# Last evictions ahead of a scale cut by banks, and shorter reduction chains, in a fused convolution kernel

### What is the reference?

```python
def dense(x, w1..w4, w6, H):                  # x: 16 x 32 x 32 x 32, float32
    x1 = relu(conv2d(x, w1, b1, 2, 2))        # 3x3, dilation 2
    x2 = relu(conv2d(cat(x, x1), w2, b2, 2, 2))
    x3 = relu(conv2d(cat(x, x1, x2), w3, b3, 2, 2))
    x4 = relu(conv2d(cat(x, x1, x2, x3), w4, b4, 2, 2))
    fea = relu(cat(x, x1, x2, x3, x4))
    fea = einsum('ij,bcjk,lk->bcil', H, fea, H)
    return conv2d(fea, w6, b6, 1, 1) + x

def fake_quant(x):                            # 4 bits, one scale per tensor
    scale = max(max(abs(x)) / 7, 1e-8)
    return clip(round(x / scale), -8, 7) * scale

def quantised(x, w1, w2, w3):                 # 32 -> 192 -> 192 -> 32 planes
    o = relu(conv(fake_quant(x), fake_quant(w1)))                         # 1x1
    o = relu(conv(fake_quant(o), fake_quant(w2), padding=1, groups=192))  # depthwise 3x3
    return conv(fake_quant(o), fake_quant(w3)) + x                        # 1x1
```

### What was edited?

The last tile that VectorE and the last that ScalarE take of the last depthwise pair are evicted in halves, bank by bank; the first half waits for a semaphore `c2_ahead` that the matmul at the end of turn 9 of 0 to 11 raises. Partial maxima (`accum_out`) go to columns beside the folded tile, in 16 bits, so that one reduction takes both, where two took them. For the scale of the first quantised convolution, the columns of `keep.mx` up to the last image but one are reduced to `keep.most` ahead of the last image's transposition back; TensorE turns this column and the last image's column into one row of 256, which is reduced at once. The last image's transposition and its `stage3` are done in two halves, with `stage3` writing to a bank of `sums_ps`. One filler matmul goes between the two scale steps of c1, and three ahead of the last `stage3`.

```diff
+            def turn_s1_last():
+
+                dve.wait_ge(s1_done, PAIRS - 1 + (2 + GRANT))
+                dve.wait_ge(s3_done, 2 * PAIRS - 1 + (GRANT - 1))
+                for half in range(2):
+                    o = slice(C // 2 * half, C // 2 * (half + 1))
+                    nc.vector.transpose(
+                        Zt[:, 1, :].rearrange("p (o l) -> p o l", l=S)[:, o],
+                        mixed(PAIRS - 1, 1).rearrange("p j (g o) -> p o g j", o=C)[:, o]).then_inc(zt_done, 1)
+
             def turn_back(p, u):
...
                     St[:, u].rearrange("p (l i) -> p l i", i=C),
-                    banks(p, u)[:, 2 + u, 0:PX // 4].rearrange("p (o l) -> p l o", o=C)).then_inc(st_done, 1)
+                    (sums_ps if is_before_last(p) else mix_ps)[:, 2 + u, 0:PX // 4].rearrange("p (o l) -> p l o", o=C))\
+                    .then_inc(st_done, 1)
...
                     largest(p - 1, *before)
-                    turn_s1(p, 1)
+                    turn_s1_last()
                     largest_last(0)
+                    dve.wait_ge(mx_done, GRANT + PAIRS)
+                    nc.vector.tensor_reduce(keep.most[:], keep.mx[:, 0:PAIRS], AX.X, ALU.max).then_inc(keep.most_ready, 1)
                     turn_back(p, 1)
...
+            def stage3_last():
+
+                zt = Zt[:, 1, :].rearrange("p (o q l) -> p q o l", q=4, o=C)
+                for half in range(2):
+                    pe.wait_ge(zt_done, 2 * PAIRS + (half + GRANT))
+                    for q in range(4):
+                        last = nc.tensor.matmul(
+                            sums_ps[32 * q:32 * q + 32, 3, NP * half:NP * half + NP], hr[:],
+                            zt[:, q, C // 2 * half:C // 2 * (half + 1)], start=True, stop=True,
+                            skip_group_check=True)
+                last.then_inc(s3_done, 1)
+
             def idle(count):
...
                     pe.wait_ge(st_done, p * 2 + (1 + GRANT))
-                    idle(5)
-                    stage3(p, 1)
+                    idle(2)
+                    stage3_last()
                     idle(2)
...
         Iq = I[:].bitcast(BF16)
-        c1_peak = sb("c1_peak", [NP, len(C1_DVE) + 1])
+        c1_tree = sb("c1_tree", [NP, TREE + len(C1_DVE)], F16)
         c1_most = sb("c1_most", [NP, 2, PX], F16)
-        c2_peak = sb("c2_peak", [NP, 3])
+        c2_tree = sb("c2_tree", [NP, HALF // 2 + 3], F16)
         edge = sb("edge", [NP, 2])
...
             for b in (0, 2):
-                act.wait_ge(c2_done, (NG - 1) * NB + (b + 1))
                 for h in range(2):
+                    if b == 2 and h == 0:
+                        act.wait_ge(c2_ahead, 1)
+                    else:
+                        act.wait_ge(c2_done, (NG - 1) * NB + (b + 1))
                     at = slice(HALF * h, HALF * h + HALF)
...
                                          bias=keep.w2_bias[:, NG - 1:NG]).then_inc(c2_last, 1)
-                act.wait_ge(c2_last_dve, b // 2 + 1)
-                nc.scalar.activation(I[:, NG - 1, b + 1, 0:PX], I[:, NG - 1, b + 1, 0:PX], ACT.Relu).then_inc(c2_relu, 1)
-            act.wait_ge(c2_relu, 2)
+                for n, at in enumerate((slice(0, PX),) if b == 0 else (slice(0, HALF), slice(HALF, PX))):
+                    act.wait_ge(c2_last_dve, b // 2 + 1 + n)
+                    nc.scalar.activation(I[:, NG - 1, b + 1, at], I[:, NG - 1, b + 1, at], ACT.Relu).then_inc(c2_relu, 1)
+            act.wait_ge(c2_relu, 3)
...
                 dve.wait_ge(turned, n + 1)
-                nc.vector.tensor_reduce(top[0:1, n:n + 1], turned_ps[0:1, 0:NP], AX.X, ALU.max)\
+                nc.vector.tensor_reduce(top[0:1, n:n + 1], turned_ps[0:1, 0:NP if n else 2 * NP], AX.X, ALU.max)\
                     .then_inc(top_ready, 1)
...
             dve.wait_ge(keep.made, MADE)
-            dve.wait_ge(keep.mx_done, GRANT + PAIRS + 1)
-            nc.vector.tensor_reduce(stat[:, 0:1], keep.mx[:], AX.X, ALU.max).then_inc(stat_ready, 1)
             rescale(0, between=keep_w1_bias)
...
                 nc.vector.tensor_scalar(c1_tile(by_tile, n), c1_slot(ps, n), 0.0, 0.0, ALU.max, ALU.max,
-                                        accum_out=c1_peak[:, m:m + 1]).then_inc(c1_out_dve, 1)
+                                        accum_out=c1_tree[:, TREE + m:TREE + m + 1]).then_inc(c1_out_dve, 1)
             for i in range(since, len(C1_PAIRS)):
...
                                          in1=c1_most[:, 0, HALF:PX], op=ALU.max))
-            link(nc.vector.tensor_tensor(out=c1_most[:, 0, 0:HALF // 2], in0=c1_most[:, 1, 0:HALF // 2],
-                                         in1=c1_most[:, 1, HALF // 2:HALF], op=ALU.max))
-            link(nc.vector.tensor_reduce(c1_peak[:, len(C1_DVE):], c1_most[:, 0, 0:HALF // 2], AX.X, ALU.max))
-            nc.vector.tensor_reduce(stat[:, 1:2], c1_peak[:], AX.X, ALU.max).then_inc(stat_ready, 1)
+            link(nc.vector.tensor_tensor(out=c1_tree[:, 0:TREE], in0=c1_most[:, 1, 0:TREE],
+                                         in1=c1_most[:, 1, TREE:HALF], op=ALU.max))
+            nc.vector.tensor_reduce(stat[:, 1:2], c1_tree[:], AX.X, ALU.max).then_inc(stat_ready, 1)
             rescale(1)
...
-            def take_last(b):
-
-                dve.wait_ge(c2_done, (NG - 1) * NB + (b + 1))
-                nc.vector.tensor_scalar(I[:, NG - 1, b, 0:PX], ps[:, 2 * b:2 * b + 2].rearrange("p k n -> p (k n)"),
+            def take_first_last():
+
+                dve.wait_ge(c2_done, (NG - 1) * NB + 2)
+                nc.vector.tensor_scalar(I[:, NG - 1, 1, 0:PX], ps[:, 2:4].rearrange("p k n -> p (k n)"),
                                         keep.w2_bias[:, NG - 1:NG], 0.0, ALU.add, ALU.max,
-                                        accum_out=c2_peak[:, b // 2:b // 2 + 1]).then_inc(c2_last_dve, 1)
+                                        accum_out=c2_tree[:, HALF // 2:HALF // 2 + 1]).then_inc(c2_last_dve, 1)
+
+            def take_last(h):
+
+                if h == 0:
+                    dve.wait_ge(c2_ahead, 1)
+                else:
+                    dve.wait_ge(c2_done, NG * NB)
+                nc.vector.tensor_scalar(I[:, NG - 1, 3, HALF * h:HALF * h + HALF], ps[:, 6 + h],
+                                        keep.w2_bias[:, NG - 1:NG], 0.0, ALU.add, ALU.max,
+                                        accum_out=c2_tree[:, HALF // 2 + 1 + h:HALF // 2 + 2 + h])\
+                    .then_inc(c2_last_dve, 1)
...
                                                  in1=I[:, NG - 1, 2, HALF * h:HALF * h + HALF], op=ALU.max))
-                link(nc.vector.tensor_tensor(out=c2_most[:, 0, 0:HALF // 2], in0=most[:, 0:HALF // 2],
+                link(nc.vector.tensor_tensor(out=c2_tree[:, 0:HALF // 2], in0=most[:, 0:HALF // 2],
                                              in1=most[:, HALF // 2:HALF], op=ALU.max))
-                link(nc.vector.tensor_reduce(c2_peak[:, 2:3], c2_most[:, 0, 0:HALF // 2], AX.X, ALU.max))
...
             last_peaks(NG - 2)
+            take_first_last()
+            fold_first()
+            take_last(0)
             take_last(1)
-            fold_first()
-            take_last(3)
             fold_third()
-            dve.wait_ge(c2_last_dve, 2)
-            nc.vector.tensor_reduce(stat[:, 2:3], c2_peak[:], AX.X, ALU.max).then_inc(stat_ready, 1)
+            dve.wait_ge(c2_last_dve, 3)
+            nc.vector.tensor_reduce(stat[:, 2:3], c2_tree[:], AX.X, ALU.max).then_inc(stat_ready, 1)
             rescale(2)
...
-                pe.wait_ge(stat_ready, n + 1)
-                nc.tensor.transpose(turned_ps[0:1, 0:NP], stat[:, n:n + 1], ident[:]).then_inc(turned, 1)
+                if n:
+                    pe.wait_ge(stat_ready, n)
+                    nc.tensor.transpose(turned_ps[0:1, 0:NP], stat[:, n:n + 1], ident[:]).then_inc(turned, 1)
+                else:
+                    pe.wait_ge(keep.most_ready, 1)
+                    nc.tensor.transpose(turned_ps[0:1, 0:NP], keep.most[:], ident[:])
+                    pe.wait_ge(keep.mx_done, GRANT + PAIRS + 1)
+                    nc.tensor.transpose(turned_ps[0:1, NP:2 * NP], keep.mx[:, PAIRS:PAIRS + 1], ident[:])\
+                        .then_inc(turned, 1)
                 if between:
...
             keep_busy(2)
-            for links in range(LINKS + 1, LINKS + 5):
+            for links in range(LINKS + 1, LINKS + 4):
                 pe.wait_ge(chain, links)
...
                             last.then_inc(c2_half, 1)
+                    if n == C2_AHEAD and two and g == NG - 1:
+                        last.then_inc(c2_ahead, 1)
                 last.then_inc(c2_done, 2)
...
             keep_busy(2, 4)
-            pe.wait_ge(c2_last_dve, 2)
+            pe.wait_ge(c2_last_dve, 3)
             keep_busy(2, 4)
...
 C2_TURNS = {4: 2, 8: 6, 10: 8}
+
+C2_AHEAD = 9
 LINKS = 0
-C2_LINKS = LINKS + 11
+C2_LINKS = LINKS + 9
+TREE = HALF // 2
 C1_TILES = NG * NB
```

### What did one profiled run look like?

The page is one execution under the profiler, slowest core; times in us unless marked ns, Lnnn a source line. Parts: engine busy times, 40 slices in busy tenths (PEclk is TensorE's granted clock), DMA queues, the critical chain, the costliest instruction groups (busy, mean ns, idle before and its releaser), DMA issues.

```text
span 375.6 us, 7790 instructions
## 1 busy us (share of the span) xinstructions
PE 357.3 (95%) x2891; PEld 266.1 (71%) x2891; DVE 280.4 (75%) x528; ACT 234.6 (62%) x384; POOL 11.2 (3%) x15
## 2 busy tenths in 40 slices
PE   8979899999999999899999999999999898899984
PEld 7867877887697869687987888697876342466621
DVE  4857678847956894789479748946897699677886
ACT  5445849645953684278449545941886796277774
POOL 2000000020030000000000000000020000000000
PEclk9999999999999999999999999999999999999998
DMA  7747335224431533341345225132400000000006
GB/s 233 224 101 190 78 84 169 53 49 106 138 91 40 122 108 78 79 126 66 77 97 155 66 49 122 49 92 66 117 2 3 0 1 0 2 4 2 2 3 223
DMA packets 19630, 30.67 MB, mean 82 GB/s; under 512 B 4496, under 2 KB 11792, under 8 KB 19600
## 3 DMA queue, kind: packets, MB, share of 16 engines
q1 hardware_dynamic: 18960, 29.35, 29.4%
q10 hardware_dynamic: 640, 0.92, 1.1%
HBM read 10.86 MB, written 2.10 MB: 34 GB/s over the span
## 4 chain that ended last, share of the span: by engine, by line
PE 73%; DVE 11%; DMA 6%; ACT 3%; issue 3%; SPq 2%; ACTq 0%; DVEq 0%
PE sums_ps L774 22%; PE mix_ps L876 12%; PE ps L1424 9%; PE mix_ps L905 6%; DMA D<-D 5%; PE sums_ps L832 5%; PE mix_ps L880 4%; PE mix_ps L832 3%; PE ps L1383 3%; DVE part L504 2%; PE ps L1366 2%; DVE part L510 1%; PE mix_ps L816 1%; DVE D L495 1%; PE mix_ps L1006 1%
## 5 line engine op out<-in xcount | busy, mean ns | idle before, releaser
L774 PE MATMUL sums_ps<-D,w_hl 128*128 128x480 f32 (+1 forms) x504 | 118.1, 388 | 2.0 <-DMA D<-D 1.7
L774 PEld LDWEIGHTS sums_ps<-D,w_hl 128*128 128x128 f32 x504 | 93.2, 188 | 28.0 <-DMA D<-D 5.7
L876 PE MATMUL mix_ps<-mix_hl,F_hl 128*128 128x288 f32 x360 | 64.3, 296 | 1.0 <-ACT Y L398 1.0
L398 ACT ACTIVATE Y<-mix_ps 128x288 f32<-128x288 f32 x120 | 48.9, 410 | 21.6 <-PE mix_ps L880 9.7
L876 PEld LDWEIGHTS mix_ps<-mix_hl,F_hl 128*128 128x128 f32 x360 | 55.4, 190 | 2.8 <-ACT Y L398 1.6
L336 ACT ACTIVATE r<-sums_ps,bias_sb 64x512 f32<-64x512 f32 x28 | 19.1, 682 | 42.0 <-PE sums_ps L774 41.9
L504 DVE TENSOR_TENSOR part<-mix_ps,part 64x512 f32<-64x512 f32 x16 | 11.1, 693 | 36.4 <-PE mix_ps L832 36.1
L880 PE MATMUL mix_ps<-mix_hl,X 96*128 96x288 f32 x120 | 35.2, 298 | 0.0
L1424 PE MATMUL ps<-q_q,diag 64*64 64x512 bf16 x576 | 33.4, 388 | 0.6 <-DVE q_q L1223 0.6
L1092 ACT ACTIVATE q_I<-ps,w_bias 128x1024 f32 x20 | 21.2, 1110 | 15.8 <-PE ps L1424 15.8
L356 ACT ACTIVATE D<-part 64x512 fp32r<-64x512 f32 x16 | 10.7, 668 | 31.6 <-DVE part L510 31.6
(11 more groups left out here) (140 smaller groups left out, 483.7 us busy)
## 6 DMA issues: line engine op xcount, KB each, us to landing
D<-D SPq DMA_DIRECT2D x88, 112.0 KB, 2.3
x_own<-in_x_pads SPq DMA_DIRECT2D x16, 256.0 KB, 3.3
F<-r SPq DMA_DIRECT2D x64, 64.0 KB, 2.0
F<-in_x_mix SPq DMA_DIRECT2D x16, 128.0 KB, 2.4
F<-part SPq DMA_DIRECT2D x32, 64.0 KB, 2.0
xb<-in_x_res SPq DMA_DIRECT2D x8, 256.0 KB, 2.7
out<-q_res SPq DMA_DIRECT2D x3, 512.0 KB, 2.8
w_raw<-in_w_conv SPq DMA_DIRECT2D x6, 192.0 KB, 4.1
```

The source lines that it names most:

```text
L398: nc.scalar.activation(Y[:, u, g], banks(p, u)[:, g % 4, 0:MIX], ACT.Copy).then_inc(y_out, 1)
L774: last = nc.tensor.matmul(tap_out(conv_sums(s, u)[:, bank, :], d), w_hl[:, wp, n, d, :], tap_in(D[f][u][:, xp], d), start=start and d == 1 ...
L876: nc.tensor.matmul(y, F_hl[u][:, xp, h, k], mix_hl[:, wp], start=n == 0, stop=False, skip_group_check=True)
```

### What were the times without the change?

| | |
|---|---|
| measured, median of 3 | 377.32 us |
| profiled execution, its own time | 377.43 us |
| span in its trace | 375.6 us |
| busy: PE, DVE, ACT | 357.3, 280.4, 234.6 us |
| chain that ended last | PE 73%, DVE 11%, DMA 6%, ACT 3%, issue 3% |
| depthwise matmuls, L1424 | 576, busy 33.4 us |
| filler L1352 in the chain at 319.78 | 0.39 us |
| granted clock of TensorE from 356.5 to 359.5 us | 1.00 of full speed |

### Did it help?

The kernel needs nearly the same time, 0.46% less.

The change takes 375.53 us (median of 16 runs, 373.78 to 376.79) against 377.35 us (16 runs, 376.38 to 379.33): a ratio of 0.9954, 95% interval 0.9937 to 0.9970, or 1.8 us. The forecast was 376.4 us, between 375.8 and 377.3.

A forecast was written before the change was run, and what follows sets the result against it. The kernel was taken as one long chain in which TensorE waits for short VectorE work at three joints. Terms of 0.05, 0.25, 0.2, 0.25 and 0.2 us, about 0.95 off 377.3, gave 376.4 us, 8 times in 10 between 375.8 and 377.3.

The forecast's parts named there:

- same within 0.5%: Whole kernel: forecast outcome at chance 0.83, against 0.10 for faster by over 0.5% and 0.07 for slower.
- The forecast sum: All three joints: 0.05 + 0.25 + 0.2 + 0.25 + 0.2, about 0.95 us or 0.25% of 377.3.
- The halved last transposition and transform bring 0.05 us: End of dense block: halving gains 0.05 us, as VectorE's added reductions let the turn back start at about 292.2 as before.
- Taking the maximum of the old columns early, less the longer row, brings 0.25 us: End of dense block: 0.16 us reduction and about 0.2 handovers go, row of 256 adds about 0.14; net 0.25 us.
- One reduction for two and a filler less at the second joint bring 0.2 us: Ahead of second quantised convolution: 0.42 and 0.16 us reductions become one of 0.42, a 0.39 us filler goes; 0.2 us.
- The halved eviction brings 0.25 us and the merged reduction 0.2 us: Ahead of third quantised convolution: first half starts about 0.45 us earlier, halves end near 357.6 instead of 357.86; merging gives 0.2.
- the way to a slower kernel that the forecast named: At the split instructions: cuts cost more than their overlap gives, and the kernel takes 377.9 us; slower had chance 0.07.

### Why was the prediction right in its parts and wrong in its time?

The kernel got faster by 0.46% (0.9954, interval 0.9937 to 0.9970). The forecast, "same within 0.5%", 376.4 us and no lower than 375.8, had the sum of the changed parts right and the measured time 0.9 us too high.

**The main cause of what the change brings** is that three stretches of the one long chain got shorter by 0.31, 0.21 and 0.42 us, 0.94 us in sum: the waits of TensorE for VectorE's short work at the end of the dense block and ahead of the second and the third quantised convolution (the first, second and third joint). That is half of the 1.8 us measured; the other half is no part of these stretches. The forecast sum was 0.95 us. The three figures came back to 0.02 us in every execution profiled: with the whole change 5.95, 3.77 and 4.61 us, and again 5.95, 3.77 and 4.60; with the end of the dense block alone 5.95, 3.99 and 5.02; with the other two alone 6.25, 3.76 and 4.61; before 6.26, 3.98 and 5.03, and before with nothing but an unused tile 6.25, 3.99 and 5.03. They add up and do not touch each other, and all behind them moved up, as forecast: from the last image's transposition to the end of the span it was 85.4 us before, 84.4 to 84.5 us in three executions of the whole change.

- *The halved last transposition and transform bring 0.05 us, since VectorE's own reductions hold up the turn back.* This term was too small: the turn back came 0.15 us sooner. The two halves of the transposition took 1.31 us for 1.25, the transform behind the second one 0.47 us for 0.68, and the two reductions ended at 291.05, just ahead of the transform at 291.08. The forecast had let the two reductions and the waits between them last until the turn back's old place; the gaps between them were 0.04 and 0.05 us.
- *Taking the maximum of the old columns early, less the longer row, brings 0.25 us.* Its own figures, 0.16 and 0.2 less 0.14, make 0.22 us, and it brought 0.16. The reduction and handovers that went are worth what was forecast: the last transposition of maxima starts 0.06 us behind the last values' maximum (293.53 against 293.05 + 0.42), where it was 0.42 us. The 256 elements took 0.41 us for 0.28. But the row was read 0.39 us behind the start of that transposition, where it was 0.31. A second transposition and a filler matmul of 0.39 us now stand ahead of it in the chain, which was not in the forecast; whether they cost these 0.08 us was not isolated. Together with the term above the joint gave 0.31 us where 0.30 was forecast, by two errors against each other.
- *One reduction for two and a filler less at the second joint bring 0.2 us.* Measured 0.21: a reduction of 0.44 us is followed by the transposition of maxima 0.04 us later.
- *The halved eviction brings 0.25 us and the merged reduction 0.2 us.* Measured 0.23 and 0.19, by evicting the last tile whole again with all else kept (4.84 us against 4.61 and 5.03). The first half began 0.22 us ahead of the last depthwise matmul's end, held by VectorE's own fold, not by the sums; two halves took 1.43 us of VectorE (354.68 to 356.11) where the whole took 1.28.
- The rule of the Trainium skill, "PSUM — Partial Sum Buffer", section "Summary: rules for kernel authors", that sums are read while a matmul runs if it writes another bank, is what the early start of the first half goes by. The trace agrees as far as it goes: the first half, read for 0.22 us beside the depthwise matmuls, took 0.75 us, and so did the second, read behind them; filler matmuls ran beside both. For VectorE reading PSUM the Trainium skill's "VectorE: DVE Perf Modes", section "The TRN2 errata — SBUF-src ops pay a fixed extra latency per instruction", gives a fixed 120 cycles of 0.96 GHz for each instruction, by which one cut more would cost an estimated 0.125 us. Here a cut cost 0.06 us at the transposition and 0.15 us at the eviction, both of which read PSUM. So the way to a slower kernel that the forecast named, cuts that cost more than their overlap gives, did not come about: both joints with a cut got shorter.

**The step that failed** is the last one: that the measured time is the 377.3 us of three runs less the sum, to within 0.6 us downward. The dense block ahead of the change is not a constant. Its end, the start of the last image's transposition, lay at 288.95, 289.24, 289.33, 289.36, 290.14, 290.23, 291.77 and 293.90 us in eight profiled executions, and the two extremes had the same dense block at the same addresses. Once the start was 0.90 us earlier than in the profile of the kernel before with nothing of that block moved or changed. The profile of the change happened to stand at 289.24 and that of the kernel before at 290.23: that is the other 0.99 us of the 1.9 us between their spans.

In the traces two things stretch the block. The first is its start. In all eight TensorE works from 1.34 us on, but the first 18 matmuls of the first convolution took from 4.3 to 5.5 us: in the kernel before they start 0.40 us apart up to 7.4 us and 0.22 us behind that, with only the second and third joint changed 0.22 us from 4.9 us on. By this spacing TensorE ran for longer at the lower of its two levels, 1.2 instead of 2.4 GHz. ScalarE's first eviction began at 8.34 us in the one and at 7.36 in the other, and anywhere from 7.11 to 8.34 in the eight. The Trainium skill's "TensorE: Matmul & The Clock Gate", section "Part 1: The HAM clock gate (the "warmup" mystery)", says that the point at which the clock rises varies from run to run, by 0.5 us either way. The traces agree that it varies; here it lay between 4.4 and 7.4 us, a wider range, and the measurement decides.

The second is a clock that falls again. The granted clock of TensorE fell early in three of the eight, to a mean of 0.72 between 24 and 30 us in one and to 0.75 to 0.96 from 12 to 36 us in the longest one; ahead of it the engine had waited for the first transfers. But with 4.10 us busy of 6 one execution kept the full clock and with 4.17 another lost it, and the latter's dense block ended at 290.14 us, 0.09 us sooner than that of the former. Neither thing explains all of the 0.99 us between the profiles before and after: both kept a granted clock of 1.00 up to that point, and the start accounts for 0.31 us.

**What stays open.** How much of the 1.8 us in the medians is chance. They differed by 1.8 us at first, by 1.9 us in a second set (375.59 against 377.45 us, ratio 0.9951, 0.9925 to 0.9978) and by 1.3 us with the tiles not shifted (ratio 0.9974, 0.9954 to 0.9995). The ratio that 0.94 us makes, 0.9975, is inside the last two intervals and just outside the first. But all three lie below it, and taken together the 40 timings of the change have a median of 375.57 us against 377.09 us in 52 of the kernel before: 1.5 us, and 1.1 to 1.8 us when both sets are drawn again at random. The two partial changes on the other hand gained less than their stretches, 0.3 and -0.2 us where these give 0.63 and 0.31. So chance is not proven, and no run isolates another cause. That the shift of 32 bytes makes the rest is ruled out, since the shift alone gave 1.0008 (0.9985 to 1.0031). In the traces the change acts nowhere outside the three stretches.

Sorting the timings by mean granted clock does not settle it. At 0.998 or more (18 of the 52 and 18 of the 40) the medians are 376.22 and 375.28 us, 0.94 us apart; but between 0.995 and 0.998 they are 1.5 us apart (376.96 against 375.49), and at 0.995 or less 1.4 us (377.88 against 376.44). That the first of these is the sum of the stretches to 0.01 us is luck. The mean is also no clean measure of the clock that the work had: in the profile of the kernel before it is 0.996, although the clock reads 1.00 until TensorE's last matmul has ended at 371.15 us; it falls to 0.50 behind that, from 373 us on, where it costs nothing.

### What carries over to other kernels?

A sum of small terms read from rows at the places where an engine hands over can hold to a few hundredths of a microsecond, each term to 0.1 us; the range of the median has to be made from the spread of the unchanged part as well, which three runs within 1.5 us do not show. Where the gain looked for is 0.25%, compare stretches of the trace that begin behind the noisy part, down to the end of the span: here 85.4 against 84.5 us, where the medians of 12 or 16 timings wander by more than half of the gain. A mean clock over the whole execution counts its idle end too, so sorting by it is a weak help. When an instruction is cut so that its first half overlaps its producer, look at which engine is free first: here the first half began 0.22 us ahead of the last matmul's end, set by the consumer's own earlier work.

### What did the runs show of the hardware?

- The stretches behind the dense block came back to 0.02 us over eight profiled executions of seven kernels; from the first quantised tile to the last fold of 1,024 columns it was 21.30 or 21.31 us, and from the edges' scale to the end of the depthwise matmuls 34.64 or 34.65 us each time. The dense block, with transfers in its chain, ended anywhere within 5 us.
- The clock loss that costs time comes early: below 1.00 in stretches from 12 to 36 us in the longest trace, and 1.00 in every stretch from 42 to 370 us in all eight. Behind the last matmul it falls once more.
- At the very start the granted clock reads 1.00 while the matmuls' spacing shows the lower level: 7 matmuls from 5 to 7 us in one execution, 11 in another, of the same kind.
- A reduction of a single partition's row of 256 in PSUM took 0.41 us, one of 128 took 0.28 us; a reduction of 128 x 256 in 16 bits in SBUF 0.42 us, of 128 x 259 the same 0.42 and of 128 x 262 0.43 us. The few columns put beside the tile cost 0.01 us at most.
